# A quantised feed-forward stage: integer weights in two passes, with the low-rank term computed on its own

## What was changed

The rounded weights stay as integers (w1, w2), each one matrix instead of a high and a low part. A product with them has two passes: high and low part of the activations. The step of w1 is not multiplied in. Instead the layer norm's reciprocal deviation is computed from variance/step² + epsilon/step² (lora.wide holds 1/step² and epsilon/step²), which makes the rows step times as large; the step of w2, times the gate's tanh, is applied where the result is added to x.

The low-rank term is no longer multiplied into the weights. Its down-projection for the first layer is one product per chunk (lower), whose result is rounded and split (low), and up-projected by one further pass per hidden block (raised). For the second layer the down-projection's 32 columns stand beside w2 (288 columns in all); the 32 columns of the result are copied out (keep_low2), transposed (turn_low2), split (low2), and one closing pass per token tile adds the up-projection (close). The low-rank matmuls of the gate stage (delta_piece) and the additions and splits of the weights are gone; splits of the small factors come in.

The order in the feed-forward stage changes too. There is one PSUM bank (turned) for transposes and low-rank results where there were two (zt), three for the hidden layer where there were four, and four of 512 columns for the output where there were two. The transposes of chunk n+1 are made in two halves between the output products of chunk n; the closing pass and the addition to x of chunk n happen within the hidden layer of chunk n+1; row statistics are made one chunk further ahead. The diff, cut to its core:

```diff
-        self.w1_hi, self.w1_lo = sb("w1_hi", [P, self.KD, self.FF]), sb("w1_lo", [P, self.KD, self.FF])
-        self.w2_hi, self.w2_lo = sb("w2_hi", [P, self.KF, self.D]), sb("w2_lo", [P, self.KF, self.D])
+        self.G = 2 * rank
+        self.WIDE = self.D + self.G
+        self.w1, self.w2 = sb("w1", [P, self.KD, self.FF]), sb("w2", [P, self.KF, self.WIDE])
+        self.down, self.up = sb("down", [P, self.KD, P]), sb("up", [P, self.FF + self.D])
         self.b1, self.b2 = sb("b1", [P, self.KF], F32), sb("b2", [P, self.D], F32)
-        self.scale, self.inv = sb("scale", [P, 2], F32), sb("inv", [P, 2], F32)
+        self.scale, self.inv, self.inv2 = sb("scale", [P, 2], F32), sb("inv", [P, 2], F32), sb("inv2", [P, 2], F32)
+        self.wide = sb("wide", [P, 2], F32)
...
+                dve.tensor_scalar(inv2[:, i:i + 1], inv[:, i:i + 1], 2.0, None, ALU.mult).then_inc(inverted, 1)
+                if i == 0:
+                    chained(dve.tensor_tensor(lora.wide[:, 0:1], inv[:, 0:1], inv[:, 0:1], ALU.mult))
+                    chained(dve.tensor_scalar(lora.wide[:, 1:2], lora.wide[:, 0:1], LN_EPS, None, ALU.mult))
 
             def quantise(i):
                 flat = w_raw[i][:]
+                kept = lora.w1[:].rearrange("p a b -> p (a b)") if i == 0 else lora.w2[:, :, 0:D]
                 chained(dve.tensor_scalar(flat, flat, inv[:, i:i + 1], ROUND, ALU.mult, ALU.add))
                 chained(dve.tensor_scalar(flat, flat, -ROUND, QMAX, ALU.add, ALU.min))
-                chained(dve.tensor_scalar(flat, flat, -QMAX - 1.0, scale[:, i:i + 1], ALU.max, ALU.mult))
-
-            def add_delta():
-                flat = w_raw[0][:]
-                dve.wait_ge(delta_kept, PIECES)
-                dve.tensor_tensor(flat, flat, delta[0][:], ALU.add).then_inc(summed, 1)
-
-            def add_delta_w2():
-                flat = w_raw[1][:]
-                dve.wait_ge(delta_kept, 2 * PIECES)
-                dve.tensor_tensor(flat, flat, delta[1][:], ALU.add).then_inc(summed_w2, 1)
-
-            def low_part_w2():
-                dve.wait_ge(hi_w2_done, 2)
-                dve.tensor_tensor(lora.w2_lo[:].rearrange("p a b -> p (a b)"), w_raw[1][:], lora.w2_hi[:].rearrange("p a b -> p (a b)"),
-                                  ALU.subtract).then_inc(lo_w2_done, 1)
-
-            def low_part():
-                dve.wait_ge(hi_done, lora.KD)
-                dve.tensor_tensor(lora.w1_lo[:].rearrange("p a b -> p (a b)"), w_raw[0][:], lora.w1_hi[:].rearrange("p a b -> p (a b)"),
-                                  ALU.subtract).then_inc(lo_done, 1)
+                dve.tensor_scalar(kept, flat if i == 0 else flat.rearrange("p (a b) -> p a b", a=lora.KF), -QMAX - 1.0, None,
+                                  ALU.max).then_inc(rounded, 1)
+
+            def split_down():
+                dve.wait_ge(down_loaded, 16)
+                dve.wait_ge(padded, 1)
+                for c in range(lora.KD):
+                    copies = lora.down[:, c, 0:3 * G].rearrange("p (g k r) -> p g k r", g=3, k=2)
+                    row = down_raw[:, c:c + 1, :].broadcast_to([P, 3, R])
+                    dve.tensor_copy(copies[:, :, 0, :], row).then_inc(down_hi_done, 1)
+                    dve.wait_ge(down_hi_done, c + 1)
+                    dve.tensor_tensor(copies[:, :, 1, :], row, copies[:, :, 0, :], ALU.subtract).then_inc(down_lo_done, 1)
+                raw = down_raw[:, lora.KD:, :]
+                hi, lo = [lora.w2[:, :, D + R * k:D + R * (k + 1)] for k in range(2)]
+                dve.tensor_copy(hi, raw).then_inc(down_hi_done, 1)
+                dve.wait_ge(down_hi_done, lora.KD + 1)
+                dve.tensor_tensor(lo, raw, hi, ALU.subtract).then_inc(down_lo_done, 1)
+
+            def raise_lo(i):
+                cols = slice(0, lora.FF) if i == 0 else slice(lora.FF, lora.FF + D)
+                dve.wait_ge(up_hi_done, i + 1)
+                last = lora.up[2 * G:3 * G, cols]
+                dve.scalar_tensor_tensor(out=last, in0=up_raw[2 * G:, cols], scalar=inv2[2 * G:3 * G, i:i + 1], in1=last,
+                                         op0=ALU.mult, op1=ALU.subtract).then_inc(up_lo_done, 1)
...
-            def delta_piece(k):
-                i, q = divmod(k, PIECES)
-                after(pe, delta_kept, k - 1)
-                if i == 0:
-                    c, cols = q // 2, slice(PIECE * (q % 2), PIECE * (q % 2 + 1))
-                    mm = pe.matmul(delta_ps[k % 2], a1[:, c * P:(c + 1) * P], b1t[:, cols], start=True, stop=True)
-                else:
-                    for h in range(2):
-                        mm = pe.matmul(delta_ps[k % 2][:, HALF * h:HALF * (h + 1)], a2[:, (2 * q + h) * P:(2 * q + h + 1) * P], b2t,
-                                       start=True, stop=True)
-                mm.then_inc(delta_done, 1)
...
-                pe.wait_ge(delta_kept, 2 * PIECES)
...
-    HR = 4
+    HR = 3
     GR = 2
-    EARLY = 6
+    EARLY = 5
...
-        hid = [ctx.enter_context(nc.psum_tensor(f"b_hid{i}", [P, TOK], F32)) for i in range(HR)]
-        zt = [ctx.enter_context(nc.psum_tensor(f"b_zt{i}", [P, TOK], F32)) for i in range(KD)]
-        y = [ctx.enter_context(nc.psum_tensor(f"b_y{i}", [P, 2, D], F32)) for i in range(T // 2)]
+        hid = [bank(f"hid{i}", [P, TOK]) for i in range(HR)]
+        turned = bank("turned", [P, TOK])
+        y = [bank(f"y{t}", [P, 512]) for t in range(T)]
...
-                    act.activation(zt_hi[:, c, :], zt[c][:], ACT.Copy).then_inc(zt_hi_done, 1)
-
-            def gelus(n):
+                    act.activation(zt_hi[:, c, :], turned[:], ACT.Copy).then_inc(zt_hi_done, 1)
+
+            def round_low(n):
+                act.wait_ge(low_done, n + 1)
+                act.activation(low[:], turned[:], ACT.Copy).then_inc(low_hi_done, 1)
+
+            def round_low2(n):
+                act.wait_ge(low2_turned, n + 1)
+                act.activation(low2[:], turned[:], ACT.Copy).then_inc(low2_hi_done, 1)
+
+            def gelu(n, m):
+                act.wait_ge(hid_done, n * KF + m + 1)
+                act.wait_ge(gelu_lo, n * KF + m + 1)
+                act.activation(g_full[:, m % GR, :], hid[m % HR][:], ACT.Gelu,
+                               bias=b1[:, m:m + 1]).then_inc(gelu_full, 1)
+                act.activation(g_hi[:, m, :], hid[m % HR][:], ACT.Gelu,
+                               bias=b1[:, m:m + 1]).then_inc(gelu_hi, 1)
+
+            round_low(0)
+            for m in range(KF):
+                gelu(0, m)
+            with act.Fori(0, CHUNKS - 1) as n:
+                split_zt(n + 1)
+                round_low(n + 1)
                 for m in range(KF):
-                    act.wait_ge(hid_done, n * KF + m + 1)
-                    act.wait_ge(gelu_lo, n * KF + m + 1)
-                    act.activation(g_full[:, m % GR, :], hid[m % HR][:], ACT.Gelu,
-                                   bias=b1[:, m:m + 1]).then_inc(gelu_full, 1)
-                    act.activation(g_hi[:, m, :], hid[m % HR][:], ACT.Gelu,
-                                   bias=b1[:, m:m + 1]).then_inc(gelu_hi, 1)
-
-            with act.Fori(0, CHUNKS - 1) as n:
-                gelus(n)
-                split_zt(n + 1)
-            gelus(CHUNKS - 1)
+                    gelu(n + 1, m)
+                    if m == 0:
+                        round_low2(n)
             act.wait_ge(w_loaded, 64)
             for k in (1, 0, 2, 3):
                 if k == 3:
                     act.wait_ge(wc_scaled, 1)
                 act.activation(attn.w_hi[:, :, D * k:D * (k + 1)], w_raw[:, :, D * k:D * (k + 1)], ACT.Copy).then_inc(w_hi_done, 1)
+            round_low2(CHUNKS - 1)
...
-                pool.tensor_scalar(rstd[:], mean_var[:, :, 1], LN_EPS, None, ALU.add).then_inc(var_eps, 1)
+                pool.tensor_scalar(rstd[:], mean_var[:, :, 1], lora.wide[:, 0:1], lora.wide[:, 1:2], ALU.mult, ALU.add).then_inc(var_eps, 1)
...
-                    dve.tensor_tensor(zt_lo[:, c, :], zt[c][:], zt_hi[:, c, :], ALU.subtract).then_inc(zt_lo_done, 1)
-
-            def split_gelu(n):
-                for m in range(KF):
-                    dve.wait_ge(gelu_hi, HR + n * KF + m + 1)
-                    dve.wait_ge(gelu_full, n * KF + m + 1)
-                    dve.tensor_tensor(g_lo[:, m, :], g_full[:, m % GR, :], g_hi[:, m, :],
-                                      ALU.subtract).then_inc(gelu_lo, 1)
-
-            def add_x(n):
-                for h in range(T // 2):
-                    dve.wait_ge(y_done, n * (T // 2) + h + 1)
-                    dve.wait_ge(x_biased, n * T + T)
-                    xs = x_all[:, bass.ds(n * T + 2 * h, 2), :]
-                    dve.tensor_tensor(xs, xs, y[h][:], ALU.add).then_inc(x_added, 1)
-
-            dve.sem_inc(gelu_lo, GR)
-            for done in (stats_done, mv_done, z_done):
-                dve.sem_inc(done, T)
-            for done in (zt_done, zt_hi_done, zt_lo_done):
-                dve.sem_inc(done, KD)
```

(239 more changed lines are left out.)

79 lines of the change are left out of this document (28 added, 51 removed).

## The computation

```python
def fake_quant_weight(w, bits=8):
    qmax = 2.0 ** (bits - 1) - 1
    scale = jnp.max(jnp.abs(w)) / qmax
    wq = jnp.clip(jnp.round(w / scale), -qmax - 1, qmax) * scale
    return w + jax.lax.stop_gradient(wq - w)

def qat_lora_linear(x, W, b, A, B):
    Wq = fake_quant_weight(W)
    base = jnp.einsum('bsi,oi->bso', x, Wq) + b
    lora = jnp.einsum('bsr,or->bso', jnp.einsum('bsi,ri->bsr', x, A), B)
    return base + 2.0 * lora

h = qat_lora_linear(hidden_states, W_fc, b_fc, A_fc, B_fc)      # 256 -> 1024
h = jax.nn.gelu(h, approximate=False)
h = qat_lora_linear(h, W_proj, b_proj, A_proj, B_proj)          # 1024 -> 256
```

## The kernel as it stood

| what | value |
|---|---|
| median of 3 runs | 1317.41 us (1315.22 to 1317.43) |
| span of the profiled execution | 1389.1 us |
| TensorE busy in it | 1214.8 us (87%), mean granted clock 0.924 |
| VectorE, ScalarE, GpSimd busy | 875.0 us (63%), 713.7 us (51%), 425.8 us (31%) |
| DMA | 164.71 MB, mean 119 GB/s |

### Profiler output for the unedited kernel

How to read it: one execution, slowest core, us unless ns; L and a number is a source line. 1 busy time by engine, 2 the same in 40 slices (tenths; PEclk the granted TensorE clock), 3 DMA queues, 4 the chain that set the end, 5 groups by cost and what they waited for, 6 DMA issues and landing times. The chain is left out here.

```text
span 1389.1 us, 28714 instructions
## 1 busy us (share of the span) xinstructions
PE 1214.8 (87%) x9632; PEld 1021.2 (74%) x9633; DVE 875.0 (63%) x1963; ACT 713.7 (51%) x1580; POOL 425.8 (31%) x557
## 2 busy tenths in 40 slices
PE   7878887999995899999998689767899999995888
PEld 3246556989884566666666488667899999995888
DVE  4959996454535677777787266335566676662546
ACT  2478874464531466666666443124555555553343
POOL 1148876231302011111110016453033233214552
PEclk9979999999996799999999868788999999997999
DMA  8156531000006243344331056444345555534552
GB/s 287 53 206 201 198 115 46 0 0 0 0 0 109 65 99 98 79 97 100 80 87 48 13 203 217 155 170 164 123 160 165 168 161 172 164 117 171 186 190 76
DMA packets 97630, 164.71 MB, mean 119 GB/s; under 512 B 12263, under 2 KB 71835, under 8 KB 95227
## 3 DMA queue, kind: packets, MB, share of 16 engines
q1 hardware_dynamic: 87643, 136.11, 32.3%
q0 software_dynamic: 9264, 27.01, 5.9%
q10 hardware_dynamic: 624, 0.32, 0.1%
HBM read 103.66 MB, written 33.69 MB: 99 GB/s over the span
## 5 line engine op out<-in xcount | busy, mean ns | idle before, releaser
L1449 DVE TENSOR_REDUCE c_mx<-c_s 128x2 f32<-128x512 f32 x256 | 164.5, 685 | 73.1 <-PE c_s L1591 73.1
L1372 ACT ACTIVATE c_probs<-c_t 128x512 f32<-128x512 f32 x256 | 138.9, 595 | 8.8 <-PE c_t L1613 6.0
L2405 ACT ACTIVATE de_g_full<-de_hid,d_e_bias 128x256 f32<-128x256 f32 x156 | 77.1, 494 | 105.5 <-PE de_hid L34 105.5
L32 PE MATMUL de_hid<-de_zt_hi,d_e_hi 128*128 128x256 f32 x312 | 90.5, 290 | 1.4 <-DVE de_zt_lo L2429 1.4
L957 ACT ACTIVATE b_g_full<-b_hid,b_b 128x512 f32<-128x512 f32 x64 | 44.2, 691 | 90.1 <-PE b_hid L34 71.3
L1591 PE MATMUL c_s<-c_kt,c_qt 48*128 48x256 f32 x512 | 64.8, 332 | 26.9 <-DVE c_mx L1449 26.9
L34 PE MATMUL de_y_ps<-d_w_hi,de_g_lo 128*128 x312 | 88.2, 283 | 0.0
L32 PE MATMUL de_y_ps<-d_w_hi,de_g_hi 128*128 x312 | 88.1, 282 | 0.0
L33 PE MATMUL de_y_ps<-d_w_lo,de_g_hi 128*128 x312 | 88.0, 282 | 0.0
L34 PE MATMUL de_hid<-de_zt_hi,d_e_lo 128*128 128x256 f32 x312 | 87.1, 279 | 0.0
L33 PE MATMUL de_hid<-de_zt_lo,d_e_hi 128*128 128x256 f32 x312 | 87.1, 279 | 0.0
(11 more groups left out here) (385 smaller groups left out, 4159.4 us busy)
## 6 DMA issues: line engine op xcount, KB each, us to landing
d_e_raw<-in_w SPq DMA_DIRECT2D x39, 514.0 KB, 5.4
a_mb<-a_maxima SPq DMA_DIRECT2D x16, 1024.0 KB, 7.3
d_z_in<-d_z_rows POOLq DMA_DIRECT2D x39, 256.0 KB, 3.9
d_y_rows<-de_ys SPq DMA_DIRECT2D x39, 256.0 KB
c_kt<-c_k_hi SPq DMA_DIRECT2D x64, 128.0 KB, 3.1
c_qt<-c_q_hi SPq DMA_DIRECT2D x64, 128.0 KB, 3.3
d_zt_kept<-d_w_hi SPq DMA_DIRECT2D x32, 256.0 KB
d_w_hi<-d_zt_kept SPq DMA_DIRECT2D x16, 512.0 KB, 3.7
```

Of the source, the lines that this page charges most:

```text
L32: tensor.matmul(out, lhs_hi, rhs_hi, start=start, stop=False)
L1372: act.activation(probs[h % PR][:], t_ps[k][:], ACT.Exp).then_inc(exp_done, 1)
L1449: dve.tensor_reduce(mx[n % 2][:, :, k, p:p + 1], s_ps[h % SB][:], AX.X, ALU.max).then_inc(max_done, 1)
L2405: act.activation(g_full[:, m, :], hid[m][:, 0:TOK], ACT.Gelu, bias=bias[u][:, m:m + 1]).then_inc(gelu_full, 1)
```

## Timing with the edit

Run time went down by 1.2%.

| | before | after |
|---|---|---|
| median | 1317.42 us (1315.22 to 1320.5, 4 runs) | 1302.74 us (1296.56 to 1304.62, 4 runs) |
| profiled execution | 1311.9 us (second trace), 1389.1 us (first) | 1295.0 us |

The ratio is 0.9875, 95% interval 0.9847 to 0.9903: 14.7 us less. In a later group of runs, beside other kernels on one chip, the changed kernel took 1300.99 us and the ratio was 0.9890 (0.9864 to 0.9916).

What follows compares the result with a forecast made beforehand. TensorE was taken to set the feed-forward's pace: 22 us saved by passes, less 3 for waits and 3.5 for the last chunk, plus 3 in the gate stage, about 18.5 us less: 1299 us, between 1287 and 1311.

Steps and rivals of the forecast that it cites:

- The passes: Feed-forward chunks: fewer TensorE passes, 21.0 us a chunk instead of 23.7, 22 us less in eight.
- The waits inside a chunk: Feed-forward chunks: one PSUM bank shared by transposes and both low-rank results, TensorE waiting 0.4 us a chunk, 3 us.
- the Gelus: ScalarE in the feed-forward: 1.15 us for a block's two Gelus against TensorE's 1.17 for five passes, nearly setting the pace.
- The last chunk's chain: End of the last chunk: serial copy, transpose, round, subtract, close, add, about 3.5 us longer than the 0.69 us addition.
- The gate stage: Gate stage: low-rank matmuls leave the front of TensorE's queue, behind which VectorE stood 6.7 us; 3 us credited.
- The sum: Whole kernel: 22 - 3 - 3.5 + 3, about 18.5 us less, 1299 us.
- The way to slower: Feed-forward: VectorE's queue delays Gelus, TensorE waits over 3 us every chunk, clock halves; about 1330 us; slower 0.07.

## Afterwards

### Why the prediction was right, and where its terms were off

The main cause of the 14.7 us: TensorE is the engine that sets the pace of the feed-forward, busy without a gap at its full clock, and the change takes passes from it. A chunk went from 23.65 to 20.62 us, and from the first output product to the last the stage got 23.5 us shorter. About 9 us of that were given back at its two ends (2.1 and 3.7 us up to the first output product, 3.5 us behind the last), and the gate stage gave 3.0 us.

- **The passes.** The prediction counted 44 wide, 64 of 288 and 4 of 256 columns and 12 transposes, 21.0 us a chunk against 23.7. Measured 20.62 against 23.65: 3.0 us saved where it said 2.7. Most of the 0.4 us between 21.0 and 20.6 is a misread row: it took a transpose for 0.13 us, by a row whose 1.03 us include the end of the last of eight, where they start 0.108 us apart. With that, and starts 0.234 us (wide), 0.133 (288 columns) and 0.115 (256) apart, the same count gives 20.6. The Trainium skill, "TensorE: Matmul & The Clock Gate", section "Back-to-back issue gap", gives the isolated gap of a matmul as columns over 2.4 GHz plus 2.5 ns, and for a stream of weight loads and matmuls about 131 ns at 512 columns. An estimate by the first is 0.1225 us for 288 columns and 0.2158 for 512. The traces have 0.133 and 0.233 us in these streams, each pass with a weight load beside it: slower than either figure, so the measurement decides.
- **The waits inside a chunk.** It gave 0.4 us a chunk for the single bank that transposes and low-rank results share. There was next to none: TensorE was busy for 20.61 of 20.61 us, and its passes alone add up to the chunk. What makes this so is, by what the runs show, the new order of VectorE's queue, though no run has the new passes and banks with the old order throughout. When only the third pass was taken from the kernel before, in its old order, a chunk needed 19.8 us where its passes need an estimated 16.1, and the gain was 31 us of 61: the next chunk's normalisation, which waits for GpSimd, stood ahead of the first Gelu splits. With one hidden bank fewer in the kernel before it took 6.6 us more, by its trace 3.2 us in the first chunk and some 0.7 in each other. The changed kernel has the three banks and the old order in its first chunk alone, and there alone it waits for Gelus. The prediction also said that the Gelus, 1.15 us a block, would not hold up five passes, and they did not; with the first layer's low-rank passes out, so four passes and 0.94 us a block, a chunk took 0.7 us more than its passes.
- **The first chunk, missed.** The prediction had no term for it. The new order is not in the prologue: there VectorE still waits for GpSimd (deviations at 227.7 us) before the first split, and with three banks and fewer passes TensorE runs dry sooner, waits 6.0 us where it had waited 2.0, and then runs its passes 0.42 us apart instead of 0.23. In the kernel before, three banks alone raised this wait from 2.0 to 3.2 us, and two passes alone to 4.3. With the splits alone moved ahead of the normalisation the time stayed at 1300.8 us, because a second wait on VectorE, for rows that only the last chunk needs, took 4.8 us of TensorE instead. With both moved the kernel took 1291.8 us, beside 1301.0 for the changed kernel, so this term is 9.2 us by the timed runs, with 3 us of interval on either, and 5.9 us by the lengths of the stage in the traces. The granted clock was 0.75 in the ten us with the wait, against 1.00 in the same window of the kernel before, and 0.50 from 230.2 to 236.7 us. The Trainium skill, "TensorE: Matmul & The Clock Gate", section "What's actually happening", says that the array's clock is throttled to 1.2 GHz when idle and that activity releases it; the traces agree.
- **The last chunk's chain.** Said 3.5 us longer; measured 6.3 us from last product to next stage against 2.8, so 3.5.
- **The gate stage.** Credited 3 us for the low-rank matmuls that no longer stand ahead of VectorE's wait, measured 3.0. That agreement is partly luck. The wait went from about 7 us to 1.4, and with the low-rank product alone taken out of the kernel before, the stage was 5.4 us shorter and the kernel 7.0 us faster; the changed kernel gives about 2.4 of the 5.4 back in work whose parts were not separated.
- **The sum.** It said 1299 us where 1302.7 was measured, 18.5 us of gain for 14.7. For the feed-forward it had 22 - 3 - 3.5 = 15.5 us, and the traces have 14.2: passes without waits gave 8 x 3.03 = 24.2 us, the last chunk took 3.5, and the missing 6.5 us are the first chunk's. The prediction had the passes 2 us too low and the waits inside the chunks 3 us too high, and left out the first chunk's 6.5: that 5 us one way and 6.5 the other nearly cancel is luck. The rest of the difference is within what the measurement allows: the two traces differ by 16.9 us, the timed medians by 14.7, and in a later group of runs by 13.4.
- **The way to slower** that it named, VectorE's queue holding TensorE over 3 us in every chunk, did not happen in any steady chunk. It did happen once, in the first, with the fall of the clock that it described.

The low-rank terms computed apart have their price: without the second one the kernel took 1280.4 us, without the first 1277.8 us, 18 and 19 us less than with both. By its passes alone a chunk without either would take an estimated 16.1 us, and the change came from 23.65 to 20.62: the terms use up 4.5 of the 7.5 us that two passes instead of three offer. The 16.1 were never reached; in the old order such a chunk took 19.8 us.

The Trainium skill, "PSUM — Partial Sum Buffer", section "Specifications (TRN2)", gives a partition eight banks of 512 FP32 values, so each 288-column output tile takes a bank of its own, and three are left for the hidden layer beside the shared one. No run here shows that limit itself; what a bank fewer cost the kernel before is the 6.6 us above.

### What to carry to other kernels

When a stage's engine has no gaps, count its instructions and multiply by their measured start-to-start times; that sum was within 0.4 us a chunk, and within 0.1 us with the starts read rightly. Take the time from one start to the next, not the length of a merged row, which holds the end of its last instruction. A count says what an engine needs, not what it gets: with passes taken out and the queues of the other engines left as they were, half of the gain did not come. Price the first and the last pass of the loop separately, since a new order in the loop body does not reach the prologue, and faster work on the bounding engine exposes waits that were hidden there. When a wait is moved and the time stays, look for the next wait in the same in-order queue before giving up the theory: here one alone gave nothing and both gave 9.2 us.

### What the runs showed of the hardware that was not expected

One profiled execution of an unchanged kernel had a span of 1389.1 us where the next had 1311.9 and the timed runs 1311 to 1320; the surplus lay in two stretches behind the attention that gather and scatter rows by indirect DMA: routing (last attention matmul to first expert matmul, 219.0 us against 173.1) and combine (its first output matmul to the end, 122.6 against 92.3). A single trace's span is no measure of a kernel, while the lengths of each stage ahead of the disturbance agreed within 2 us.

TensorE's granted clock fell behind waits much shorter than a chunk. With two passes in the old order it waited 1.8 to 1.9 us for a Gelu in six chunks, and behind four of these waits the granted clock was 0.50 (for one, from 271.7 to 274.9 us); behind the other two, and behind a wait of 1.9 us in the kernel with both waits moved, it stayed at 1.00. So two waits of one length can cost different times.
